# State-space scan with its decays in PSUM and its rows spread by DMA, modulation rows and gates made on 8 partitions

**Profile.** How to read it: one execution, slowest core, us unless ns; L and a number is a source line. 1 busy time by engine, 2 the same in 40 slices (tenths; PEclk the granted TensorE clock), 3 DMA queues, 4 the chain that set the end, 5 groups by cost and what they waited for, 6 DMA issues and landing times.

```text
span 852.3 us, 8730 instructions
## 1 busy us (share of the span) xinstructions
PE 544.2 (64%) x2508; PEld 296.3 (35%) x2508; DVE 596.0 (70%) x799; ACT 340.3 (40%) x614; POOL 443.6 (52%) x254
## 2 busy tenths in 40 slices
PE   1797357666667667566636993553898885049950
PEld 1333022223223223223415882321444435028840
DVE  7898499999999999996961332865788827402322
ACT  0788443434344344320322441321677763114420
POOL 9008899999797797972479203750000005420015
PEclk9998677999898789887566997665999995559985
DMA  8200000000000000000131751398235000415713
GB/s 242 88 1 0 0 0 2 0 0 0 0 0 0 0 0 0 1 0 0 40 127 52 203 161 53 109 175 195 40 48 69 2 2 0 152 52 155 212 46 90
DMA packets 58003, 49.39 MB, mean 58 GB/s; under 512 B 6064, under 2 KB 52592, under 8 KB 57968
## 3 DMA queue, kind: packets, MB, share of 16 engines
q1 hardware_dynamic: 47760, 40.83, 19.3%
q0 software_dynamic: 2048, 4.20, 1.6%
q10 hardware_dynamic: 8160, 3.93, 1.6%
HBM read 31.51 MB, written 17.30 MB: 57 GB/s over the span
## 4 chain that ended last, share of the span: by engine, by line
DVE 37%; PE 28%; issue 14%; POOL 9%; DMA 4%; ACT 4%; SPq 2%; DVEq 1%; POOLq 0%; ACTq 0%
DVE scr L885 10%; DVE hT L885 9%; PE pb L1387 7%; PE pb L1395 6%; POOL xs L486 3%; PE pb L1492 3%; DVE xn L808 3%; PE pb L1478 3%; DVE big L834 2%; POOL big L496 2%; PE pb L1311 2%; DVE big L814 2%; DVE stats L796 1%; ACT scr L759 1%; PE pb L1378 1%
## 5 line engine op out<-in xcount | busy, mean ns | idle before, releaser
L455 POOL TENSOR_TENSOR modrow<-big,scr 128x1024 f32<-128x1024 f32 x32 | 129.9, 4075 | 20.8 <-ACT scr L655 20.8
L455 POOL TENSOR_TENSOR scr<-big,scr 128x1024 f32<-128x1024 f32 x32 | 121.8, 3821 | 9.3 <-DVE scr L885 7.0
L885 DVE TENSOR_TENSOR_SCAN scr<-dA,scr 128x1024 f32<-128x1024 f32 x32 | 108.1, 3381 | 4.2 <-POOL scr L455 4.2
L885 DVE TENSOR_TENSOR_SCAN hT<-modrow 128x1024 f32<-128x1024 f32 x32 | 104.2, 3256 | 0.0
L496 POOL DMA_INDIRECT big<-ys,posi x32 | 31.0, 970 | 131.1 <-DMA ys<-big 122.0
L679 ACT ACTIVATE scr<-pb,big 128x256 f32<-128x256 f32 x120 | 50.2, 471 | 119.0 <-PE pb L1387 118.5
L655 ACT ACTIVATE scr<-pb 128x512 f32<-128x512 f32 x64 | 38.2, 596 | 145.0 <-PE pb L1298 145.0
L1141 DVE TENSOR_REDUCE mx<-pb 128x4 f32<-128x1024 f32 x64 | 77.0, 1216 | 24.3 <-PE pb L1461 23.2
L1302 PE MATMUL pb<-bc,pick 128*128 (+1 forms) x64 | 27.7, 432 | 96.4 <-DVE scr L893 62.1
L759 ACT ACTIVATE scr<-pb 128x512 f32<-128x512 f32 x128 | 71.2, 591 | 36.7 <-PE pb L1478 35.3
L1311 PE MATMUL pb<-scr,ident 128*128 128x512 f32 x128 | 73.3, 699 | 0.0
(11 more groups left out here) (205 smaller groups left out, 1077.6 us busy)
## 6 DMA issues: line engine op xcount, KB each, us to landing
big<-in_blob SPq DMA_DIRECT2D x30, 515.5 KB, 3.8
big<-qk_parts SPq DMA_DIRECT2D x32, 192.0 KB, 5.4
xs<-big SPq DMA_DIRECT2D x4, 960.0 KB, 8.8
big<-xs SPq DMA_DIRECT2D x30, 128.0 KB, 3.6
ys<-big ACTq DMA_DIRECT2D x30, 128.0 KB, 3.6
qk_parts<-scr SPq DMA_DIRECT2D x8, 384.0 KB, 7.6
qk_parts<-scr SPq DMA_DIRECT2D x8, 256.0 KB, 7.7
x<-in_x SPq DMA_DIRECT2D x4, 256.0 KB, 5.6
```

The source lines that it names most:

```text
L455: nc.gpsimd.tensor_tensor(dBu[n % 4], u[:, :, ts(c, CH)], bsb[n % 4].unsqueeze(1).to_broadcast([P, 2, CH]), ALU.mult).then_inc(s("dBu"), 1)
L885: V.tensor_tensor_scan(hs[n % 4].rearrange("p h t -> p (h t)"), dA[n % 4][:, :, :, :].rearrange("p h b l -> p (h b l)"), dBu[n % 4].rearra ...
```

**Old kernel.**

| | before |
|---|---|
| median of 3 runs | 851.38 us (849.89 to 852.84) |
| the profiled execution: own time, span | 854.07 us, 852.3 us |
| mean granted TensorE clock | 0.814 |
| VectorE busy | 596.0 us (70%) |
| TensorE busy | 544.2 us (64%) |
| GpSimd busy | 443.6 us (52%) |
| ScalarE busy | 340.3 us (40%) |
| scan (L885), 64 instructions | 108.1 + 104.2 us |
| dBu on GpSimd (L455), 64 instructions | 129.9 + 121.8 us |
| from the first dBu (98.58 us) to the last identity matmuls (384.34 us) | 285.8 us |

**Reference program.**

```python
mod = (silu(c) @ wmod).reshape(8, 6, 1, 128)     # c: (8, 128), wmod: (128, 768), one pair per layer
sa, ca, ga, sb, cb, gb = ...                     # the six rows of each batch
ga, gb = (sign * max(|.|, 0.25) for both)        # sign is +1 at >= 0, else -1
h = layernorm(x) * (1 + ca) + sa
x = x + ga * part1(h);  h = layernorm(x) * (1 + cb) + sb;  x = x + gb * experts(h)

# part1 of layer 0, with 256 inner channels (d) and 16 states (n):
xi, res = split(h @ in_proj_w);  xi = silu(causal_conv4(xi) + conv_b)
delta, Bmat, Cmat = split(xi @ x_proj_w)         # 64, 16, 16 columns
delta = softplus(delta @ dt_proj_w + dt_proj_b) @ adj
h_n[t] = exp(delta[t] * A_n) * h_n[t-1] + delta[t] * B_n[t] * xi[t]      # per batch, per d, per n
y[t] = sum_n h_n[t] * C_n[t] + D * xi[t];  out = (y * silu(res)) @ out_proj_w
```

**Change tried.**

1. The decays dA are written to PSUM, in two buffers in place of four in SBUF.
2. The B and C values are also kept as float32 (bcf) and written to DRAM. A DMA per state spreads row B_n over 128 partitions straight into the SBUF tile that GpSimd reads; the TensorE spread of B rows and ScalarE's copies go.
3. In each chunk, 6 of the 16 products with C_n (states 0, 2, 5, 7, 10, 12) go from VectorE to GpSimd, with C_n spread by DMA too; VectorE keeps 10, with one PSUM buffer for the spread row.
4. The modulation rows of both layers are made as 8-partition tiles (one row per batch) by one matmul per layer, the gates are made there, and the result goes through DRAM to all 128 partitions by one DMA per layer, the second one behind the scan. srep, mod_rows and gates(0), gates(1) go.
5. The output projection of a chunk is issued in one piece, and the residual add comes earlier in the next chunk. Semaphores of the two expert parts are shared (f0_*, f1_* become t_*).

```diff
+POOLC = (0, 2, 5, 7, 10, 12)
+def both(q):
+    whole, n = divmod(q, NS)
+    pool = whole * len(POOLC) + sum(k < n for k in POOLC)
+    return q - pool, pool
-        dA = [sb(f"dA{k}", [P, 2, 2, L])[:, :, :, :] for k in (0, 1)] + [lent ... for k in (0, 1)]
+        dA = [pairs[k][:, :, :].rearrange("p h (b l) -> p h b l", b=2) for k in (0, 1)]     # PSUM
+        csb = [lent[:, k * CH:(k + 1) * CH] for k in (0, 1)]
 # SyncE
+            sp.wait_ge(s("gates"), 1)
+            for k in range(2):
+                sp.dma_start(mod_d[k].rearrange("(b j) -> b j", b=B), rows8[:, k, :, :].rearrange("b j d -> b (j d)")
+                             ).then_inc(s("mod_out"), 16)
+            sp.wait_ge(s("mod_out"), 32)
+            def spread_rows(k):
+                sp.dma_start(modrow[k][:, :, :, :].rearrange("p b j d -> p (b j d)"),
+                             mod_d[k:k + 1, :].to_broadcast([P, B * 4 * D])).then_inc(s(f"m_in{k}"), 16)
+            spread_rows(0)
+            for c in range(NC):
+                sp.wait_ge(s("bcf"), c + 1)
+                sp.dma_start(bc_d[:, ts(c, CH)], bcf[:, ts(c, CH)]).then_inc(s("bc_out"), 16)
+            sp.wait_ge(s("bc_out"), 16 * NC)
+            with sp.Fori(0, NC) as c:
+                for n in range(NS):
+                    sp.wait_ge(s("dBu"), c * NS + (n - 3 + CREDIT))
+                    sp.dma_start(bsb[n % 4], bc_d[n:n + 1, ts(c, CH)].to_broadcast([P, CH])).then_inc(s(f"b_in{n % 4}"), 16)
+                    if n in POOLC:
+                        i = both(n)[1]
+                        sp.wait_ge(s("hcp"), c * PC + (i - 1 + CREDIT))
+                        sp.dma_start(csb[i % 2], bc_d[NS + n:NS + n + 1, ts(c, CH)].to_broadcast([P, CH])).then_inc(s(f"c_in{i % 2}"), 16)
+            sp.wait_ge(s("scan"), NS * NC + CREDIT)
+            sp.wait_ge(s("hcp"), PC * NC + CREDIT)
+            spread_rows(1)
 # GpSimd
-            gates(0)
+            pool.wait_ge(s("rows8"), 2)
+            gate = rows8[:, :, 0:4:3, :]
+            nc.gpsimd.tensor_scalar(rows8[:, :, 2, :], rows8[:, :, 2, :], 1.0, 1.0, ALU.mult, ALU.add)
+            nc.gpsimd.tensor_scalar(sign8[:, :, :, :], gate, 0.0, None, ALU.is_ge)
...
+            def pool_c(c, n):
+                pool.wait_ge(s(f"c_in{both(n)[1] % 2}"), c * (16 * PC // 2) + 16 * (both(n)[1] // 2 + 1))
+                pool.wait_ge(s("scan"), c * NS + (n + 1 + CREDIT))
+                pool.wait_ge(s("hsum"), c * 2 * NS + (2 * n - 6 + CREDIT))
+                nc.gpsimd.tensor_tensor(hc[n % 4], hs[n % 4], csb[both(n)[1] % 2].unsqueeze(1).to_broadcast([P, 2, CH]),
+                                        ALU.mult).then_inc(s("hcp"), 1)
             with pool.Fori(0, NC) as c:
                 for n in range(NS):
-                    pool.wait_ge(s("bsb"), c * NS + (n + 1 + CREDIT))
+                    pool.wait_ge(s(f"b_in{n % 4}"), c * (16 * NS // 4) + 16 * (n // 4 + 1))
                     pool.wait_ge(s("scan"), c * NS + (n - 3 + CREDIT))
                     nc.gpsimd.tensor_tensor(dBu[n % 4], u[:, :, ts(c, CH)], bsb[n % 4]...)
+                    if n - 3 in POOLC:
+                        pool_c(c, n - 3)
 # ScalarE
-                    nc.scalar.activation(bsb[n % 4], pb[n % 2][:, :], ACT.Copy).then_inc(s("bsb"), 1)
-                        act.wait_ge(s("scan"), c * NS + (n - 3 + CREDIT))
+                act.wait_ge(s("scan"), c * NS + (n - 1 + CREDIT))
 # VectorE
-            for b in range(B):
-                V.tensor_scalar(srep[0][:, b, :], ones_f[:, :], silc[:, b:b + 1], None, ALU.mult).then_inc(s("srep0"), 1)
-            dve.wait_ge(s("gates"), 1)
+            dve.wait_ge(s("m_in0"), 16)
...
-                times_c(c, d, n)
+                if n not in POOLC:
+                    times_c(c, d, n)
 # TensorE
+            for k in range(2):
+                mm(pb[2 + k][0:B, :], silc[:, k * B:(k + 1) * B], wmod[:, k, 2 * D:6 * D], start=True, stop=True).then_inc(s("rows8p"), 1)
-                mod_rows(0, (2 * c, 2 * c + 1))
-            def b_row(c, d, n):
-                mm(pb[n % 2][:, :], pick[:, n, :], bc[:, chunk(c, d)], start=True, stop=True).then_inc(s("bbp"), 1)
...
```

More of the change, by code:

```diff
@@ L23 @@
 GT = 4
-LEAD = 4
+POOLC = (0, 2, 5, 7, 10, 12)
+OUT_AT = 3
 HEAD = 8
@@ L80, in s @@
             return sems[name]
+        pairs = [ctx.enter_context(nc.psum_tensor(f"pb{k}", [P, 2, CH], fp32)) for k in range(4)]
+        pb = [pairs[k // 2][:, k % 2, :] for k in range(8)]
         x = sb("x", [P, T])
@@ L98, in build @@
         modT = sb("modT", [P, 2, 4, B])
+        rows8 = sb("rows8", [B, 2, 4, D])
+        sign8 = sb("sign8", [B, 2, 2, D])
         modrow = [sb(f"modrow{k}", [P, B, 4, D]) for k in (0, 1)]
@@ L153, in build @@
         rden = sb("rden", [P, 4 * QUADS, 2])
-        pairs = [ctx.enter_context(nc.psum_tensor(f"pb{k}", [P, 2, CH], fp32)) for k in range(2)]
-        pb = [pairs[k // 2][:, k % 2, :] for k in range(4)] + [
-            ctx.enter_context(nc.psum_tensor(f"pb{k}", [P, CH], fp32)) for k in range(4, 8)]
         xs_d = [dram(f"xs{k}", (MT * ET, D)) for k in (0, 1)]
         ys_d = [dram(f"ys{k}", (MT * ET, D)) for k in (0, 1)]
+        mod_d = dram("mod_rows", (2, B * 4 * D))
+        bc_d = dram("bc_rows", (2 * NS, T))
         qk_d = dram("qk_parts", (2, KR // HD, HD, H, T), bf16)
@@ L168, in build @@
         u = big[:, 6 * T:8 * T].rearrange("p (h t) -> p h t", h=2)
-        srep = [big[:, 4 * T:4 * T + B * P].rearrange("p (b m) -> p b m", m=P),
-                big[:, 7 * T:7 * T + B * P].rearrange("p (b m) -> p b m", m=P)]
         drs = [scr[0:DTR, k, :] for k in (0, 1)]
         bcr = [scr[DTR:DTR + 2 * NS, k, :] for k in (0, 1)]
+        bcf = hT[64:96, :, :].rearrange("p b l -> p (b l)")
         bmid = [scr[DTR:DTR + 2 * NS, 2 + k, 0:CH // 2].bitcast(bf16) for k in (0, 1)]
@@ L233, in build @@
         ALL_W = 16 * len(W_LOADS)
-        CONSTS, LATE_CONSTS = 7, 9
+        CONSTS, LATE_CONSTS = 7, 5
         CREDITED = {
[L239 to L242, removed]
+            "Activation": "ys_out0 ys_out1 ys_out2 ys_out3 ys_out4 ln2_hT  ln0_hT f0_h2T f1_h2T t_h1",
+            "DVE": "scan hc yg x_a t_ys t_ytT",
+            "PE": "hsum outp t_yp",
+            "Pool": "dBu hcp",
         }
@@ L252, in apart, with wait_hc @@
             eng.sem_inc(s("apart"), 1)
+        DC, PC = both(NS)
+        def wait_hc(eng, c, q):
+            if q % NS in POOLC:
+                eng.wait_ge(s("hcp"), c * PC + (both(q)[1] + 1 + CREDIT))
+            else:
+                eng.wait_ge(s("hc"), c * DC + (both(q)[0] + 1 + CREDIT))
         block = ctx.enter_context(nc.Block())
@@ L396, in _ @@
             nc.gpsimd.memset(big[:, 6 * T:6 * T + MT * P], 0.0).then_inc(s("zeroed"), 1)
-            for k in range(4):
-                nc.gpsimd.memset(dA[k][:, :, :, 0:1], 0.0).then_inc(s("late_consts"), 1)
             nc.gpsimd.memset(pick[:, :, :], 0.0).then_inc(s("pool_step"), 1)
@@ L423, in _ @@
             nc.gpsimd.memset(bc[:, :], 0.0).then_inc(s("late_consts"), 1)
[L426 to L444, removed]
@@ L446, in _ @@
-            gates(0)
-            pool.wait_ge(s("u"), NC)
+            pool.wait_ge(s("rows8"), 2)
+            gate = rows8[:, :, 0:4:3, :]
+            nc.gpsimd.tensor_scalar(rows8[:, :, 2, :], rows8[:, :, 2, :], 1.0, 1.0, ALU.mult, ALU.add)
+            nc.gpsimd.tensor_scalar(sign8[:, :, :, :], gate, 0.0, None, ALU.is_ge).then_inc(s("pool_step"), 1)
+            pool.wait_ge(s("pool_step"), own.next())
+            nc.gpsimd.tensor_scalar(sign8[:, :, :, :], sign8[:, :, :, :], 2.0, -1.0, ALU.mult, ALU.add).then_inc(s("pool_step"), 1)
@@ new lines, in _ @@
+            pool.wait_ge(s("pool_step"), own.next())
+            nc.gpsimd.tensor_tensor(gate, gate, sign8[:, :, :, :], ALU.mult).then_inc(s("pool_step"), 1)
+            pool.wait_ge(s("pool_step"), own.next())
+            nc.gpsimd.tensor_scalar(gate, gate, 0.25, None, ALU.max).then_inc(s("pool_step"), 1)
+            pool.wait_ge(s("pool_step"), own.next())
+            nc.gpsimd.tensor_tensor(gate, gate, sign8[:, :, :, :], ALU.mult).then_inc(s("gates"), 1)
+            pool.wait_ge(s("u"), NC)
@@ L456, in _ @@
                                             ALU.mult).then_inc(s("dBu"), 1)
+                    if n - 3 in POOLC:
+                        pool_c(c, n - 3)
             pool.wait_ge(s("dBu"), NS * NC + CREDIT)
-            for b in range(B):
-                nc.gpsimd.tensor_scalar(srep[1][:, b, :], ones_f[:, :], silc[:, B + b:B + b + 1], None, ALU.mult
-                                        ).then_inc(s("srep1"), 1)
+            pool.wait_ge(s("m_in0"), 16)
             def sublayer_rows(k):
@@ L519, in spread_v @@
                 last.then_inc(s("vz"), 1)
+            pool.wait_ge(s("m_in1"), 16)
             nc.gpsimd.tensor_tensor(gbo, modrow[1][:, :, 0, :], arow[:, 1:2, :].to_broadcast([P, B, D]), ALU.mult
@@ L562, in modulate @@
```

(103 more changed lines are left out.)

46 lines of the change are left out of this document (18 added, 28 removed).

**Forecast.** The prediction took VectorE and GpSimd, both full and taking turns at SBUF in the 285.8 us scan, as the bound. Savings of 65 + 10 + 6 = 81 us, less a few us, gave 773 us, range 742 to 815.

**Effect.** Change in run time: -9.3%.

| | before | after |
|---|---|---|
| median | 852.11 us (849.89 to 854.21, 4 runs) | 772.66 us (770.75 to 774.98, 4 runs) |
| ratio, 95% interval | | 0.9069 (0.9034 to 0.9104): faster |
| span of the profiled execution | 852.3 us | 771.2 us |
| first dBu starts at | 98.57 us | 89.45 us |
| layernorm statistics behind the scan start at | 397.69 us | 317.89 us |

The three stretches account for the whole difference of the two spans: 9.1 us ahead of the scan, 70.7 in it, 1.3 behind it, together 81.1. The dBu is GpSimd's product of u with the spread row B_n; the statistics are those of the layernorm that follows the scan.

What follows compares the result with a forecast made beforehand.

Steps and rivals of the forecast that it cites:

- The step on the scan: Scan stage, 285.8 us: decays in PSUM free VectorE's scan from GpSimd; 55 us per chunk, 220 in all, saving 65 us.
- The step ahead of the scan: Before the first dBu: gate wait, contention with modulation matmuls, and srep go; 10 + 6 us saved.
- The first of the two: Start, before layernorm: the 12.92 us of srep go, but loading x still bounds that, so 6 us saved.
- The second: Ahead of the scan: the gates' contention and the modulation matmuls, perhaps 5 us more saved.
- The strongest rival: Scan stage: PSUM does not free the scan, GpSimd limits at 380 us against 286; about 930 us; chance of slower 0.05.
- The milder rival: Scan stage: TensorE's lower clock, identity matmuls 3.62 us per state, holds about 4.1 per state; 810 us; no own chance.
- allowances: Whole kernel: a few us set against the 81 saved, for chunk edges and row transfers that come late.

**Why the prediction was nearly right in its sum, and where it was not.**

**The main cause.** The decays in PSUM are the main reason for the lower time. In the kernel before, VectorE's scan read both operands from SBUF and took turns with GpSimd's product that makes dBu: about 2.2 us for each, 4.30 per state, although each instruction unhindered takes 2.3 us. With the decays in PSUM both ran at 2.28 and 2.35 us side by side. With only the decays put back in SBUF the changed kernel took 888.15 us in place of 772.66, slower than the kernel before (852.11). That is 115.5 us for the place of one operand; with all products with C on VectorE it was 67.7 us (858.61 against 790.91). The Trainium skill (SBUF — State Buffer, section Who interferes with whom) says that a VectorE instruction with two SBUF inputs contends with a GpSimd instruction that reads SBUF, and that one with at most one SBUF input does not, outside VectorE's 2-port modes. The traces here agree on both sides: the scan went from 3.27 to 2.28 us, and the product whose other input lies in PSUM kept its 1.19.

**What each part is worth.** Starting from about 852 us: the modulation alone gave 844.1 (four runs, 837.2 to 845.3). With DMA rows and two decay buffers besides, still in SBUF, the kernel took 858.6, so that part costs about 14 us in itself. It clears the PSUM banks that the decays then take; with them in PSUM the kernel took 790.9. Moving six of sixteen products to GpSimd gave 772.7. That last move helps by 18 us with the decays in PSUM and hurts by 30 us (858.6 to 888.2) with them in SBUF, where most of what GpSimd is given is added to VectorE's time. The parts can't be priced one by one and added.

**The step on the scan: right, slightly small.** The forecast read, from a scan of 2.28 us in a gap of GpSimd and a product that kept its 1.19, that PSUM would free the scan, reckoned 51 us per chunk for either engine, and took 55. One of its readings was loose: of the pair of dBu of 4.65 us that it called undisturbed because VectorE was idle, the second ran beside a scan recorded from 101.05 us on, which was waiting; the length of 2.33 us each held all the same. From the first dBu to the last identity matmuls' start the stage took 216.5 us (89.49 to 305.98), 54.1 per chunk, against 285.8 before. The saving is 69.3 us where 65 was said. In the gap to 51 lie the waits: VectorE waited about 19 us for dBu tiles, GpSimd 10.3 us for rows. When the next B row was issued ahead of the C row, GpSimd's waits for rows went, but the scan stage (first dBu to the next layernorm's statistics) stayed at 229.3 against 228.4 us: the residual add, still with both operands in SBUF, stretched from 5.7 to 20.4 us, and GpSimd waited 8.8 us for scans.

**The step ahead of the scan: missed, 9.1 us for 16.** It had three terms. The wait of 5.13 us for the gates did go, and with the B rows already in SBUF the time from the last u to the first dBu fell from 7.4 us to 0.5, which is 6.8 of the 9.1. The other two terms, 6 us for no longer repeating silu(c) on VectorE and 5 for contention and matmuls, came to 2.3 us together.

The first of the two was put at 6 because loading x was to bound the start. It did not: the layernorm started 9.2 us earlier (19.31 to 10.10). But of that start 5.5 us were given back by the end of the convolution. Normalising now lay beside GpSimd's building of the selector matrix and, behind it, its gates on 8 partitions, and took 10.0 us for 4.2; with half of the matrix left out it took 7.9 and the scan began 3.6 us sooner.

The second was put at 5 because GpSimd's gates stretched VectorE's work ahead of the scan. They did: two pairs of products ahead of the matmuls with adj were recorded with 5.10 and 4.52 us, and after the change with 2.36 each. But TensorE's 32 matmuls with adj lay beside them and took nearly as long as before:

```profile
72.88 16.43 PE L1285 MATMUL pb<-scr,adj 128*128 128x512 f32 x32 [4.98 <-DVE scr L867]
```

```profile
71.23 15.80 PE L1317 MATMUL pb<-scr,adj 128*128 128x512 f32 x32 [4.41 <-DVE scr L898]
```

From the start of these products to the end of the last u only 1.2 us were won (20.2 to 19.0). And the stretch before them, from the convolution's end to the softplus, got longer, 19.7 us for 17.3, at a lower granted clock of TensorE. The rows by stretch show start and end, length, then busy us and count of TensorE's matmuls, its weight loads, VectorE, ScalarE and GpSimd, the granted clock, the DMA share and GB/s; the first is of before, the second of after:

```profile
53.40:71.00 17.60, 14.35 (x32) 4.93 (x30) 15.18 (x24) 16.62 (x25) 4.13 (x3) 1.00 0.00 1
```

```profile
49.70:69.90 20.20, 14.02 (x22) 3.79 (x20) 13.53 (x24) 15.32 (x22) 0.00 (x0) 0.75 0.10 15
```

TensorE was busy as long with 22 matmuls as it had been with 32, and four like matmuls in the stretch took 1.96 us and then 3.73:

```profile
53.54 1.96 PE L1304 MATMUL pb<-big,xpw 128*96 128x512 f32 x4
...
60.43 3.73 PE L1304 MATMUL pb<-big,xpw 128*96 128x512 f32 x4
```

It is tempting to blame the modulation matmuls that no longer fill TensorE's gaps there, but the kernel with the modulation alone lacks them as well and passed the stretch in 16.1 us, at a clock of 0.89. Four other kernels with the same front as the change took 16.6 to 18.6 us for it. So a part of the 19.7 is of that one execution, and what lowered the clock is open.

**The strongest rival.** It was said that if PSUM did not free the scan, the 22 GpSimd instructions per chunk at 4.32 us would make a stage of 380 us and a time of about 930. The mechanism is what the kernel with decays back in SBUF shows, with 888.15 us and 333.7 us from the first dBu to the last identity matmuls (86.84 to 420.50). The figure was too large since not every GpSimd instruction met a scan: its dBu averaged 3.6 us there. The milder rival, TensorE at its lower clock holding the stage at 4.1 us per state, did not occur: the stage took 3.4 us per state, its granted clock was 0.85 and TensorE was busy for 159 of 224 us.

**The sum.** 81 us were forecast before allowances, and the two traces differ by 81.1. That the forecast of 773 us lies within 0.4 us of the measured 772.66 is luck, since two errors cancel in it: the scan stage with its end gave 70.7 for 65, the part ahead of it 9.1 for 16. What was right is the mechanism of the scan.

**What to carry to other kernels.**

Where VectorE and GpSimd are both near full and both spans are longer than the same instruction's shortest one, compare start and end times. If one engine's end marks the other's real start, the busy times add up, and work moved between them can cost time: here six products per chunk moved to GpSimd cost 30 us. Try then to put one of VectorE's two tensor operands in PSUM, even at the price of another route for what lay there (about 14 us here, for 67.7 won), and only then share work out to GpSimd (18 us won). After that, look for the VectorE instructions that GpSimd still holds up: here the residual add with two SBUF tensors (5.7 us, in one run 20.4, for 2.8) and the normalising with one (10.0 for 4.2).

**What the runs showed that was not expected.**

- A busy span can be mostly wait. The residual add, 0.69 us at the least, was recorded with 5.52 us (up to 8.55) when the B row was issued ahead of the C row and three GpSimd instructions followed each other without a gap. The Trainium skill (SBUF — State Buffer, section SBUF: two separate sides) says that the one of the two that starts first gets the shared pair of ports for the whole instruction and the other fully blocks. The trace agrees in that the add, recorded from 217.94 us on, waited for the whole of the GpSimd instruction then running (to 218.31). It does not agree in the order: two more GpSimd instructions, recorded from 218.26 and 220.57 us on, went ahead of the add. In the kernel before the same add had its turn at the first end.
- Work on few partitions may not be cheap for a neighbour: with only half of the selector matrix built, GpSimd's gates on 8 partitions were all that GpSimd did during most of the normalising (17.42 to 24.26 us), and it still took 7.9 us against 4.2. A kernel without them was not run, so that they are the reason is argued, not shown.
- Starting a stage 9.2 us earlier moved the first dBu by only 2.3 us beyond what the lost gate wait and the ready rows explain. The rest met other work of GpSimd, and then a lower granted clock of TensorE whose cause is open.
